# Expert loop of a mixture of experts: first layer computed transposed, with W1 copied to a fixed buffer as the stationary operand

**Trace summary.** How to read it: one execution, slowest core, us unless ns; L and a number is a source line. 1 busy time by engine, 2 the same in 40 slices (tenths; PEclk the granted TensorE clock), 3 DMA queues, 4 the chain that set the end, 5 groups by cost and what they waited for, 6 DMA issues and landing times. The chain is left out here.

```text
span 1442.6 us, 18438 instructions
## 1 busy us (share of the span) xinstructions
PE 944.9 (65%) x6198; PEld 688.7 (48%) x6199; DVE 774.1 (54%) x1822; ACT 357.0 (25%) x690; POOL 341.7 (24%) x414
## 2 busy tenths in 40 slices
PE   6792764576776476776576776476300499999980
PEld 5571553455655354655354555365200265655550
DVE  4785567764657764757764757764240132323324
ACT  1110232422224422224422224421000122222210
POOL 1442310023220022320023320022047222222220
PEclk9786896787776877876877876875555699999995
DMA  7423600000000000000000000000196311111115
GB/s 239 124 79 92 150 9 1 0 1 9 17 11 1 0 1 11 18 9 1 0 1 11 10 1 1 0 1 9 45 345 206 114 52 53 51 51 55 50 41 202
DMA packets 67262, 74.74 MB, mean 52 GB/s; under 512 B 9895, under 2 KB 59744, under 8 KB 67184
## 3 DMA queue, kind: packets, MB, share of 16 engines
q1 hardware_dynamic: 51867, 54.35, 12.7%
q0 software_dynamic: 5568, 11.73, 2.4%
q10 hardware_dynamic: 9754, 7.68, 1.7%
HBM read 47.51 MB, written 26.22 MB: 51 GB/s over the span
## 5 line engine op out<-in xcount | busy, mean ns | idle before, releaser
L954 POOL TENSOR_TENSOR t_sc<-t_sc,t_mx 101x592 f32<-101x592 f32 x64 | 76.6, 1196 | 297.0 <-DVE t_mx L768 297.0
L1087 PE MATMUL ps<-t_xt,attn_w 128*128 128x296 f32 x384 | 132.5, 487 | 6.0 <-ACT t_xt L991 6.0
L1163 PE MATMUL ps<-t_v,t_pt 111*64 111x51 f32 (+3 forms) x1536 | 91.1, 234 | 26.5 <-ACT t_pt L1020 26.2
L1163 PEld LDWEIGHTS ps<-t_v,t_pt 111*64 111x64 f32 (+1 forms) x1536 | 85.8, 146 | 45.8 <-issue 45.8
L1140 PE MATMUL ps<-t_region,t_qt 64*37 64x148 f32 (+1 forms) x1024 | 63.4, 374 | 64.7 <-DVE t_v L753 37.4
L1544 PE MATMUL ps<-ew,mxt 128*128 x208 | 105.4, 630 | 0.0
L935 POOL TENSOR_TENSOR t_rstd<-t_var,half 99x3 f32<-99x3 f32 x32 | 28.2, 880 | 324.9 <-DVE t_var L713 324.5
L1562 PE MATMUL ps<-ew,mht 128*128 x416 | 103.0, 390 | 0.0
L1597 DVE COPY mht<-ps 128x512 f32<-128x512 f32 x52 | 35.7, 687 | 123.9 <-PE ps L1553 123.9
L1087 PEld LDWEIGHTS ps<-t_xt,attn_w 128*128 128x128 f32 x384 | 80.7, 226 | 30.8 <-issue 9.9
L1512 POOL DMA_INDIRECT weighted_d<-mo,result_row x52 | 50.5, 971 | 172.2 <-issue 166.8
(11 more groups left out here) (208 smaller groups left out, 1882.2 us busy)
## 6 DMA issues: line engine op xcount, KB each, us to landing
ew<-in_W SPq DMA_DIRECT2D x32, 512.0 KB, 6.0
x<-in_x SPq DMA_DIRECT2D x8, 864.0 KB, 5.3
xs_d<-filler SPq DMA_DIRECT2D x2, 3354.0 KB, 26.4
mx<-xs_d SPq DMA_DIRECT2D x52, 129.0 KB, 2.0
t_h_in<-tokens_d SPq DMA_DIRECT2D x8, 297.0 KB
base_d<-t_qf SPq DMA_DIRECT2D x8, 297.0 KB
xn<-base_d SPq DMA_DIRECT2D x1, 2376.0 KB
ew<-weighted_d ACTq DMA_DIRECT2D x8, 297.0 KB
```

The lines of the kernel that those rows point to most:

```text
L954: g.tensor_tensor(s3, s3, c.mx2[0:PR, q % 2, :].unsqueeze(2).broadcast_to([PR, H, T]), ALU.subtract)\
L1087: mm = t.matmul(c.ps[:, bank, 0:NT], w[:, which, i, P * f:P * f + P], c.xt[:, i, 0:NT], start=(i == 0), stop=(i == 1))
L1163: mm = t.matmul(c.ps[64 * i:64 * i + m, 3, Y0 + DV * h:Y0 + DV * (h + n)], c.pt[:, g, 64 * i:64 * i + m], c.v[:, 2 * (q % NPAIR) + i, h:h ...
```

**Timings so far.**

| what | value |
|---|---|
| measured time, median of 3 | 1446.6 us (1446.15 to 1450.65) |
| span of the profiled execution, from its first to its last instruction | 1442.6 us (no time of its own is given beside the three above) |
| mean granted TensorE clock | 0.782 |
| PE busy | 944.9 us (65%) |
| PEld (weight loads) busy | 688.7 us (48%) |
| DVE busy | 774.1 us (54%) |
| ACT busy | 357.0 us (25%) |
| POOL busy | 341.7 us (24%) |

**Computes.**

```python
B, S, D, E, H = (2, 256, 256, 16, 512)
TOP_K = 2
xt = x.reshape(-1, d)
logits = (xt @ Wr + br) / TEMP
probs = jax.nn.softmax(logits, axis=-1)
w, idx = jax.lax.top_k(probs, TOP_K)
w = w / jnp.clip(jnp.sum(w, axis=-1, keepdims=True), 1e-09)
comb = jnp.zeros((T, E), dtype=xt.dtype)
comb = comb.at[jnp.arange(T)[:, None], idx].add(w)
h = jax.nn.gelu(jnp.einsum('td,edh->teh', xt, W1) + b1, approximate=False)
o = jnp.einsum('teh,eho->teo', h, W2) + b2
y = jnp.einsum('teo,te->to', o, comb)
y = xt + y
```

**Change tried.** The first layer gives h transposed: a 128x128 block of W1 is the stationary operand and the turned x (128 columns) moves. So that the address of the stationary operand doesn't depend on the expert, VectorE first copies the expert's W1 with b1 beside it (128x1028 fp32) to a fixed buffer. b1 is a column per partition now, and enters as the bias of the gelu activation, of which there are four per tile (128x128 each). The transposes of h and the copy of them out of PSUM are gone, and so is the split of b1 into bf16 parts in the setup. TensorE turns the x of the next iteration right ahead of the second layer of the same context.

```diff
@@ setup: small_vector, store_small @@
-        for n in range(2):
-            v.tensor_copy(ebp[n][0][:, :], eb[n][:, :]).then_inc(split, 1)
...
+        v.tensor_copy(ebp[0][:, :], eb[:, :]).then_inc(split, 1)
...
@@ experts: loads @@
-                for n, (dst, src) in enumerate(((eb1, b1_d), (eb2, b2_d))):
-                    sp.dma_start(dst[:, :, :].rearrange("i e n -> i (e n)"), src).then_inc(eb_loaded, 16)
+                sp.dma_start(eb2[:, :, :].rearrange("i e n -> i (e n)"), b2_d).then_inc(eb_loaded, 16)
+                sp.dma_start(ew1[:, :, 2 * EH:W1W], d.b1c).then_inc(eb_loaded, 16)
...
@@ experts: TensorE @@
-                    t.matmul(c.ps[:, 1, :], ones_bf[0:3, :], eb1[:, bass.ds(e, 1), :].rearrange("i o n -> i (o n)"),
-                             start=True, stop=False)
                     t.wait_ge(c.xt_ready, it + 1)
-                    for f in range(2):
-                        mm = t.matmul(c.ps[:, 1, :], c.xt[:, f, :],
-                                      ew1[:, bass.ds(e, 1), f, :].rearrange("p o n -> p (o n)"),
-                                      start=False, stop=(f == 1))
-                    mm.then_inc(c.h_mm, 1)
+                    t.wait_ge(c.w1_ready, it + 1)
+                    for f in range(FE):
+                        for i in range(2):
+                            mm = t.matmul(c.ps[:, 1 + f // 2, P * (f % 2):P * (f % 2) + P],
+                                          c.w1[:, EH * i + P * f:EH * i + P * f + P], c.xt[:, i, :],
+                                          start=(i == 0), stop=(i == 1))
+                        if f % 2:
+                            mm.then_inc(c.h_mm, 1)
                 for c in cs:
                     if not last:
                         turn_x(c, it + 1)
-                    t.wait_ge(c.gelu, it + 1)
-                    for f in range(4):
-                        tr = t.transpose(c.ps[:, 2, P * f:P * f + P], c.h[:, P * f:P * f + P], k.ident[:, :])
-                    tr.then_inc(c.h_turned, 1)
-                for c, e in zip(cs, experts_of):
+                    e = t.value_load(tile_expert[0:1, bass.ds(it * 2 + c.s, 1)], min_val=0, max_val=E - 1)
                     if not first:
                         t.wait_ge(c.o_ready, it)
                     t.matmul(c.ps[:, 3, 0:D], ones_bf[0:3, :], eb2[:, bass.ds(e, 1), :].rearrange("i o n -> i (o n)"),
                              start=True, stop=False)
-                    t.wait_ge(c.ht_ready, it + 1)
-                    for f in range(4):
-                        mm = t.matmul(c.ps[:, 3, 0:D], c.ht[:, P * f:P * f + P],
+                    for f in range(FE):
+                        t.wait_ge(c.gelu, it * FE + f + 1)
+                        mm = t.matmul(c.ps[:, 3, 0:D], c.ht[:, f, :],
                                       ew2[:, bass.ds(e, 1), f, :].rearrange("p o n -> p (o n)"),
-                                      start=False, stop=(f == 3))
+                                      start=False, stop=(f == FE - 1))
                     mm.then_inc(c.o_mm, 1)
@@ experts: ScalarE @@
-                    a.wait_ge(c.h_mm, it + 1)
-                    a.activation(c.h[:, :], c.ps[:, 1, :], ACT.Gelu).then_inc(c.gelu, 1)
+                    for f in range(FE):
+                        if f % 2 == 0:
+                            a.wait_ge(c.h_mm, it * 2 + f // 2 + 1)
+                        a.activation(c.ht[:, f, :], c.ps[:, 1 + f // 2, P * (f % 2):P * (f % 2) + P], ACT.Gelu,
+                                     bias=c.w1[:, 2 * EH + f:2 * EH + f + 1]).then_inc(c.gelu, 1)
@@ experts: VectorE @@
             def turned_x(c, it, first):
                 v.wait_ge(c.x_turned, it + 1)
                 if not first:
-                    v.wait_ge(c.h_mm, it)
+                    v.wait_ge(c.h_mm, it * 2)
                 v.tensor_copy(c.xt[:, :, :].rearrange("p f n -> p (f n)"), c.ps[:, 0, 0:2 * P]).then_inc(c.xt_ready, 1)
+                e = v.value_load(tile_expert[0:1, bass.ds(it * 2 + c.s, 1)], min_val=0, max_val=E - 1)
+                if not first:
+                    v.wait_ge(c.gelu, it * FE)
+                v.tensor_copy(c.w1[:, :], ew1[:, bass.ds(e, 1), :].rearrange("p o n -> p (o n)")).then_inc(c.w1_ready, 1)
...
             def body(it, first, last):
                 for c in cs:
-                    v.wait_ge(c.h_turned, it + 1)
-                    v.tensor_copy(c.ht[:, :], c.ps[:, 2, :]).then_inc(c.ht_ready, 1)
                     if not last:
                         turned_x(c, it + 1, False)
```

More of the change, by code:

```diff
@@ L70 @@
 XW = D + 2
+FE = EH // P
+W1W = 2 * EH + FE
 class Bag:
@@ L106, in build @@
     weighted_d = nc.dram_tensor("weighted_d", (2 * COLS * R + 2 * P, D), F32, kind="Internal").ap()
-    b1_d = nc.dram_tensor("b1_d", (3, E * EH), BF16, kind="Internal").ap()
     b2_d = nc.dram_tensor("b2_d", (3, E * D), BF16, kind="Internal").ap()
@@ L141, in build, with setup_embed @@
             k.br = sbt("br", [P, E])
-            phase(nc, setup_embed, d, k, h0, xs_d, weighted_d, b1_d, b2_d)
+            phase(nc, setup_embed, d, k, h0, xs_d, weighted_d, b2_d)
             phase(nc, tower, k, h0, base_d, xs_d)
-        phase(nc, experts, d, k, base_d, xs_d, weighted_d, b1_d, b2_d, out)
-def setup_embed(nc, ctx, sem, d, k, h0, xs_d, weighted_d, b1_d, b2_d):
+        phase(nc, experts, d, k, base_d, xs_d, weighted_d, b2_d, out)
+def setup_embed(nc, ctx, sem, d, k, h0, xs_d, weighted_d, b2_d):
     def sb(name, shape, dt=F32):
@@ L165, in setup_embed @@
     wsum, wscale = sb("wsum", [P, 2]), sb("wscale", [P, 2])
-    eb = [sb("eb1", [E, EH]), sb("eb2", [E, D])]
-    ebr = [sb("eb1_rest", [E, EH]), sb("eb2_rest", [E, D])]
-    ebp = [[sb(f"eb{n + 1}_part{i}", [E, (EH, D)[n]], BF16) for i in range(3)] for n in range(2)]
+    eb, ebr = sb("eb2", [E, D]), sb("eb2_rest", [E, D])
+    ebp = [sb(f"eb2_part{i}", [E, D], BF16) for i in range(3)]
     rows = lambda v, n: v.unsqueeze(0).broadcast_to([n, D])
@@ L178, in setup_embed @@
         (g2[:, :], rows(d.ln2_g, RP)), (b2[:, :], rows(d.ln2_b, RP)), (pos[:, :, :], d.pos),
-        (cls[:, :], rows(d.cls, B)), (cls_pos[:, :], rows(d.cls_pos, B)), (eb[0][:, :], d.b1), (eb[1][:, :], d.b2),
+        (cls[:, :], rows(d.cls, B)), (cls_pos[:, :], rows(d.cls_pos, B)), (eb[:, :], d.b2),
         (k.ident[:, :], d.ident), (k.filler[:, :, :], d.filler)]
@@ L222, in store_small @@
         sp.dma_start(h0[0:B * T, :].rearrange("(b t) n -> b t n", t=T)[:, 0, :], cls[:, :]).then_inc(filled, 16)
[L224 to L227, removed]
+        for i in range(3):
+            sp.wait_ge(split, (1, 3, 5)[i])
+            sp.dma_start(b2_d[i, :].rearrange("(e n) -> e n", e=E), ebp[i][:, :]).then_inc(split_out, 16)
     def start_gpsimd(g):
@@ L271, in small_vector @@
         v.tensor_copy(k.ident_bf[:, :], k.ident[:, :]).then_inc(cls_done, 1)
-        for n in range(2):
-            v.tensor_copy(ebp[n][0][:, :], eb[n][:, :]).then_inc(split, 1)
[L275 to L282, removed]
+        v.tensor_copy(ebp[0][:, :], eb[:, :]).then_inc(split, 1)
+        v.wait_ge(split, 1)
+        v.tensor_tensor(ebr[:, :], eb[:, :], ebp[0][:, :], ALU.subtract).then_inc(split, 1)
+        v.wait_ge(split, 2)
+        v.tensor_copy(ebp[1][:, :], ebr[:, :]).then_inc(split, 1)
+        v.wait_ge(split, 3)
+        v.tensor_tensor(ebr[:, :], ebr[:, :], ebp[1][:, :], ALU.subtract).then_inc(split, 1)
+        v.wait_ge(split, 4)
+        v.tensor_copy(ebp[2][:, :], ebr[:, :]).then_inc(split, 1)
     TCOLS = 2 * FH // ITERS
@@ L374, in _ @@
             sp.wait_ge(filled, 16 * 3)
-            sp.wait_ge(split_out, 16 * 6)
+            sp.wait_ge(split_out, 16 * 3)
         @block.scalar
@@ L1276, in tower, with experts @@
         block.tensor(tensor_program)
-def experts(nc, ctx, sem, d, k, base_d, xs_d, weighted_d, b1_d, b2_d, out):
+def experts(nc, ctx, sem, d, k, base_d, xs_d, weighted_d, b2_d, out):
     def sb(name, shape, dt=F32):
         return ctx.enter_context(nc.sbuf_tensor(name, shape, dt))
-    ew1 = sb("ew1", [P, E, 2, EH])
+    ew1 = sb("ew1", [P, E, W1W])
     ew2 = sb("ew2", [P, E, EH // P, D])
-    eb1, eb2 = sb("eb1_rows", [3, E, EH], BF16), sb("eb2_rows", [3, E, D], BF16)
+    eb2 = sb("eb2_rows", [3, E, D], BF16)
     ones_bf = sb("ones_bf", [P, P], BF16)
@@ L1321, in _ @@
                     sp.dma_start(dst, src).then_inc(t_loaded, 16)
-                for n, (dst, src) in enumerate(((eb1, b1_d), (eb2, b2_d))):
-                    sp.dma_start(dst[:, :, :].rearrange("i e n -> i (e n)"), src).then_inc(eb_loaded, 16)
+                sp.dma_start(eb2[:, :, :].rearrange("i e n -> i (e n)"), b2_d).then_inc(eb_loaded, 16)
+                sp.dma_start(ew1[:, :, 2 * EH:W1W], d.b1c).then_inc(eb_loaded, 16)
                 for e in range(E):
-                    sp.dma_start(ew1[:, e, :, :], d.W1[e].rearrange("(k p) n -> p k n", p=P)).then_inc(ew1_loaded, 16)
+                    sp.dma_start(ew1[:, e, 0:2 * EH].rearrange("p (k n) -> p k n", k=2),
```

(26 more changed lines are left out.)

**Forecast.** TensorE was taken to bound the expert loop; 1.6 to 1.8 us less work per iteration, minus 0.1 to 0.3 us for imperfect overlap, gave 26 × 1.5 = 39 us less. Predicted: 1408 us, range 1398 to 1426.

**Outcome.** Change in run time: -3.3%.

| | before | after |
|---|---|---|
| measured time, median | 1448.34 us (1446.15 to 1450.65, 4 runs) | 1399.37 us (1398.01 to 1399.67, 4 runs) |
| ratio | | 0.9671, 95% interval 0.9649 to 0.9693 |
| span of the profiled execution | 1442.6 us | 1397.4 us |
| mean granted clock | 0.782 | 0.773 |

A forecast was written before the change was run, and what follows sets the result against it.

The forecast's parts named there:

- TensorE bounds the loop: Expert loop: TensorE is busy for all of the 100 us shown, at a granted clock of 1.00.
- The transposes: Expert loop, TensorE: four transposes of h per tile go, about 0.5 to 0.63 us.
- The b1 matmul: Expert loop, TensorE: one per tile goes, which holds up the first layer by 0.31 us.
- The first layer would stay about as long: First layer: same columns move, loads just keep pace at 0.112 us against 0.123; 0.1 to 0.3 us per iteration for imperfect overlap.
- the fear that loads and matmuls would add up to 0.235 us: First layer: without overlap 32 records make 7.5 us instead of 3.95, time about 1496 us; chance of slower 0.06.
- The W1 copy and the four short gelus are hidden: Expert loop, VectorE and ScalarE: copy of up to 1.4 us and activations stay behind the other layer's 4 us.
- Start-up: Start of the expert loop: the first W1 copies are paid, about 2 us.
- Setup: Before the expert loop: small b1 work goes, saving about as much as the 2 us of the first W1 copies.

**Why the prediction was right.**

The time measured, 1399.37 us against 1448.34 us before, lies inside the forecast of 1398 to 1426 us, near its low end; the likeliest value, 1408 us, took the saving as 39 us where it was 49 us by the medians and 45 us by the spans. The times of the kernel before spread over 4.5 us, and beside the experiments its median was 1445.95 us, so the spans and the iterations are the better measure: 26 × 1.79 = 46.5 us. The main cause is that TensorE sets the pace of the expert loop without a gap, and about 1.8 us of its work per iteration is gone: an iteration fell from 10.07 to 8.28 us.

| part of an iteration (two tiles) | change, us | where it is measured |
|---|---|---|
| two b1 matmuls gone | −1.02 | kernel before without them: 10.07 to 9.05 |
| eight transposes of h gone | −0.81 | from 1.44 us between the layers to 0.63 us for the two turns of x that remain |
| first layer, 8 records to 32 | +0.13 | 3.44 us (without b1) to 3.57 us |
| second layers | −0.09 | 4.17 us (without b1) to 4.08 us |
| sum | −1.79 | 10.07 to 8.28 |

**TensorE bounds the loop: right.** The forecast was that what leaves TensorE's queue is what the loop gains. TensorE was busy for 100.00 of 100 us in both kernels. With four unused transposes per tile put back the time rose by 22.3 us; with the b1 matmul alone taken out of the kernel before it fell by 21.8 us. The rival cause, that TensorE had waited for the gelu or for the copy out of PSUM, is read from starts, since a duration contains a tail that could cover a short wait. Lines of the kernel before, TensorE and one of VectorE:

```profile
1203.63 0.39 PE L1540 MATMUL ps<-eb_rows,ones_bf 3*128 x1
1203.94 1.98 PE L1544 MATMUL ps<-ew,mxt 128*128 x4
1205.76 0.38 PE L1531 MATMUL ps<-ident,mx 128*128 128x128 f32 x2
...
1206.62 0.69 DVE L1597 COPY mht<-ps 128x512 f32<-128x512 f32 x1 [4.53 <-PE ps L1553]
1206.64 0.63 PE L1553 MATMUL ps<-ident,mh 128*128 128x128 f32 x4
...
1207.20 0.28 PE L1558 MATMUL ps<-eb_rows,ones_bf 3*128 x1
```

From the transposes at 1206.64 to the second layer at 1207.44 it took 0.80 us; the same steps took 0.74 us with the unused transposes, where no copy follows. So this chain held TensorE up by at most about 0.06 us per iteration, 1.6 us in all; only in the last iteration, where no x is turned, did TensorE wait 0.3 us for the gelu. The margin was small: the copy ended at 1207.31, 0.13 us ahead of the second layer that reads it.

**The transposes: right to count them, priced too high.** They were priced at 0.5 to 0.63 us for four. Put back they cost 0.87 us per eight, or 0.43 us per four: the upper price was the duration of a group, which also contains the tail of its last record.

**The b1 matmul: mis-sized.** It was priced at 0.31 us, from its start to that of the matmuls behind it. Taking it out saved 0.51 us each. With it, first layer and b1 took 1205.76 − 1201.40 = 4.36 us for two tiles, without it 3.44 us, and the second layer ahead of it took 1.83 us instead of 1.92 us from its start to the next step. The part that was missed lies on both sides of it. Behind it, the four records of a first layer took 1205.76 − 1203.94 = 1.82 us instead of 1.72 us. Ahead of it, the four records of the other first layer took 1203.63 − 1201.71 = 1.92 us, another 0.10 us. A small bf16 matmul within a stream of large fp32 ones cost more here than the distance to its next neighbour shows.

Together the work that goes was forecast at 1.6 to 1.8 us per iteration, and 1.83 us went. That this fits is partly luck: the two b1 matmuls were priced 0.40 us too low and the eight transposes 0.2 to 0.4 us too high.

**The first layer would stay about as long: right, and slightly pessimistic.** Short matmuls with a load each were forecast at 0.123 us per record with 0.1 to 0.3 us for imperfect overlap. They took 3.57 / 32 = 0.112 us. The load was scaled from the router's loads at half clock to 0.112 us at full clock; where it alone set the pace it took 0.110 us. With the moving columns halved the layer still took 3.52 us, so it is the load that sets this pace, and the fear that loads and matmuls would add up to 0.235 us did not come true. The moving side is close behind: 512 columns took 3.44 / 8 = 0.430 us, which is 0.107 us for 128. The 0.123 us came from dividing the duration of a whole group, 1.97 us, by 8; that includes its tail. First and second layers together changed by +0.04 us, where the forecast had 0.1 to 0.3 us; this and the 1.83 us are why an iteration took 8.28 us and not 8.55 us.

The Trainium skill, TensorE: Matmul & The Clock Gate, section LDWEIGHTS (loading the stationary operand), gives a load as the number of columns divided by 1.2 in ns, so 107 ns for 128 columns. At full clock the trace agrees, with 110 ns per record of the kernel that moved 64 columns; at half clock it does not, the same load took 216 ns. The same page's section Back-to-back issue gap says that the spacing in a stream of loads and matmuls "is set by *both* ops". Here 3.57 us with 128 moving columns and 3.52 us with 64 show the part of the load: fewer moving columns brought next to nothing.

**The W1 copy and the four short gelus are hidden: right, and the copy's price too high.** The copy was priced at up to 1.4 us from a copy out of PSUM; it took 0.70 us between two SBUF buffers. Made twice it left the time at 1399.54 us. ScalarE's work rose from 26.81 to 47.80 us of 100, and TensorE waited for none of it. The Trainium skill, VectorE: DVE Perf Modes, section The perf-mode tier table, has fp32 copies within SBUF at twice the base rate, and the row of 0.70 us for 1028 columns beside 0.69 us for 512 columns out of PSUM agrees.

**Start-up: about 2 us lost, as forecast, but by luck.** The forecast was that TensorE pays for the first W1 copies. The first iteration did grow, from 17.4 to 19.3 us, and TensorE did wait 1.36 us for the first copy. But up to the turn of x that follows the first layers it took 11.57 us, against 11.60 us before: that turn waits for a transfer of x anyway (2.81 us, before 2.70 us). The whole 1.9 us came behind this wait, where TensorE ran 6 us at a granted clock of 0.50, a level of 1.2 GHz, and the kernel before at 1.00. Nor can this be put down to the change: with the unused transposes put back the kernel waited 3.12 us at the same place, kept 1.00, and its first iteration took 17.45 us. There is one profile of each kernel, and what decides whether the clock falls at that wait stays open.

**Setup: about 2 us gained, not shown.** The small b1 work in the setup was forecast to save about as much as start-up costs. The expert loop began 1.7 us earlier, at 1131.96 instead of 1133.64 us. But the kernel after and three variants of it, all with the new setup, began it between 1131.96 and 1134.51 us, and the kernel before without the b1 matmul, with the old setup, at 1136.46 us, so 1.7 us is within what the profiles scatter.

**What to carry to other kernels.**

Where TensorE has no gap, a product computed transposed saves the turning of its output, and its price is the extra loads of stationary blocks. They cost little while the load of a block takes no longer than the columns that move over it; at 128 fp32 columns each the two balance here (0.110 against 0.107 us). Price a term of a full queue by distances between starts over a whole iteration with and without it, not by durations of groups, which contain a tail, nor by the distance to the next record, which misses what a small matmul does to its neighbours. An engine with idle time next to the bound one can take a copy for nothing, here 0.70 us of VectorE per tile, even twice. And check a start-up term from one fixed point to the next: a wait that is new can end in one that was there already.

**What the runs showed of the hardware that was not expected.**

A three-row bf16 matmul ahead of a first layer cost TensorE 0.51 us, of which only 0.31 us lie between it and its successor; the records on either side of it took 0.10 us longer each. The load of a 128x128 fp32 block takes 0.110 us per record at the full granted clock and 0.216 us at half of it, so it can't be priced without the clock. And the length of a wait for x at the loop's start didn't tell what the clock would do: 2.70 us left it at 1.00 in the kernel before and 3.12 us in the kernel after with unused transposes, but 2.81 us was followed by 6 us at 0.50 in the kernel after, and 3.27 us in the one before without b1.
